# VectorE's copy of the transposed probabilities moved ahead of the rope additions in a two-layer transformer kernel

### Which function is being tuned?

```python
x = L0_attn_x                                   # (4, 512, 256) float32
xn = layernorm(x)
x = x + L0_attn(xn) + L0_moe(xn)                # first layer
xn = layernorm(x)
x = x + L1_attn(xn) + L1_ffn(xn)                # second layer

# L0_attn, 16 heads of 128, causal
q, k, v = heads(x @ Wq), heads(x @ Wk), heads(x @ Wv)
q, k = rope(q), rope(k)
attn = softmax(where(causal, -1e30, q @ k.T / sqrt(128)))
out = concat_heads(attn @ v) @ Wo
# L0_moe: softmax router over 64 experts, top 6, up to 64 tokens each,
#   silu(x @ Wg) * (x @ Wu) @ Wd per expert, weighted sum, plus a shared expert
# L1_attn: 16 heads of 16, scores to the 4th power; L1_ffn: ternary weights, gelu
```

### What was edited?

In VectorE's part of `attend` the copy of PSUM bank 4 to `pT`, with its two waits, moves up. It stood behind the two rope additions, the shared expert's addition, the routing work of iteration 0 (`inner_chores`) and the first half of `combine_tile`; it now stands ahead of all of these, just behind the first addition of outputs. Everything else keeps its order.

```diff
                 if j % 2 and (inner or g >= 5):
                     add_outputs(g, j, 0, combine)
+                if inner or 2 <= g <= STEPS + 1:
+                    dve.wait_ge(pT_ps, 3 * (g - 2) + 2)
+                    need(dve, ctx_ps, g - 2)
+                    v.tensor_copy(pT[:, 512:1024], ps[:, 4 * 512:5 * 512]).then_inc(pT_dve, 1)
                 if project:
                     for n, (t, s) in enumerate(((qr, qs), (kr, ks))):
                         dve.wait_ge(scaled, 2 * g + n + 1)
                         dve.wait_ge(crossed, 2 * g + n + 1)
                         v.tensor_tensor(t[:], t[:], s[:], ALU.add).then_inc(roped, 1)
...
                 if isinstance(i, int) and (i, j) in inner_chores:
                     inner_chores[i, j]()
                 if combine and g > PER * COMBINE_AT:
                     combine_tile(g - 1 - PER * COMBINE_AT, g - 4, range(TOPK // 2))
-                if inner or 2 <= g <= STEPS + 1:
-                    dve.wait_ge(pT_ps, 3 * (g - 2) + 2)
-                    need(dve, ctx_ps, g - 2)
-                    v.tensor_copy(pT[:, 512:1024], ps[:, 4 * 512:5 * 512]).then_inc(pT_dve, 1)
                 point(i, j, 4)
```

### Where does the old version spend its time?

The page is one execution under the profiler, slowest core; times in us unless marked ns, Lnnn a source line. Parts: engine busy times, 40 slices in busy tenths (PEclk is TensorE's granted clock), DMA queues, the critical chain, the costliest instruction groups (busy, mean ns, idle before and its releaser), DMA issues.

```text
span 1484.3 us, 22382 instructions
## 1 busy us (share of the span) xinstructions
PE 1241.9 (84%) x7624; PEld 919.2 (62%) x7624; DVE 917.0 (62%) x1512; ACT 663.8 (45%) x1391; POOL 705.8 (48%) x719
## 2 busy tenths in 40 slices
PE   3978869999999999999999958887574869788785
PEld 3756657777777777777887746565443555545552
DVE  5479955555565565566777647777355564656454
ACT  2332234545445454445444535554321737475551
POOL 1245844544544454453433668778432624343223
PEclk9889889999999999999999989999786888889795
DMA  6000022211211221210020121345320000000001
GB/s 230 1 1 1 2 76 66 79 47 53 91 66 50 74 69 47 91 52 11 1 86 0 44 66 49 46 58 76 37 26 11 1 1 1 1 1 1 0 2 57
DMA packets 27791, 62.04 MB, mean 42 GB/s; under 512 B 5586, under 2 KB 12243, under 8 KB 27315
## 3 DMA queue, kind: packets, MB, share of 16 engines
q1 hardware_dynamic: 18690, 38.58, 7.7%
q0 software_dynamic: 7712, 20.98, 7.5%
q10 hardware_dynamic: 1296, 1.36, 0.3%
HBM read 52.51 MB, written 8.39 MB: 41 GB/s over the span
## 4 chain that ended last, share of the span: by engine, by line
PE 22%; DVE 10%; POOL 8%; issue 7%; ACT 6%; DMA 1%; POOLq 0%; DVEq 0%; ACTq 0%
POOL grow L483 3%; PE ps L1593 2%; PE ps L1574 2%; PE ps L1284 2%; POOL pr L499 2%; PE ps L1286 2%; PE ps L1285 2%; DVE sq L1164 2%; PE ps L1409 2%; PE ps L1423 2%; PE ps L1480 2%; DVE acc L946 1%; PE ps L1544 1%; PE ps L1545 1%; ACT sq L714 1%
## 5 line engine op out<-in xcount | busy, mean ns | idle before, releaser
L499 POOL TENSOR_SCALAR pr<-pr,rl 128x128 f32<-128x128 f32 (+3 forms) x256 | 219.4, 871 | 1.0 <-DVE rl L976 0.9
L1480 PE MATMUL ps<-pT,vt 128*128 128x512 f32 (+3 forms) x512 | 159.6, 451 | 70.3 <-DVE pT L1004 68.5
L492 POOL TENSOR_TENSOR qs<-qs,rope_q 128x512 f32<-128x512 f32 x64 | 83.1, 1299 | 256.7 <-ACT qs L659 242.7
L646 ACT ACTIVATE pr<-ps,nmax 128x128 f32<-128x128 f32 (+3 forms) x256 | 132.3, 524 | 144.0 <-DVE nmax L961 130.2
L1423 PE MATMUL ps<-kr,qr 128*128 128x128 f32 (+3 forms) x512 | 186.9, 489 | 0.0
L1480 PEld LDWEIGHTS ps<-pT,vt 128*128 128x128 f32 x512 | 96.3, 197 | 131.5 <-DVE pT L1004 75.3
L679 ACT COPY ctxT<-ps 128x512 f32<-128x512 f32 x64 | 37.5, 586 | 251.8 <-PE ps L1480 251.8
L961 DVE TENSOR_REDUCE nmax<-ps 128x1 f32<-128x128 f32 (+3 forms) x256 | 115.2, 485 | 45.3 <-PE ps L1424 40.8
L1409 PE MATMUL ps<-wo,ctxT 128*128 128x256 f32 x512 | 132.9, 405 | 8.2 <-DVE acc L938 7.5
L569 POOL TENSOR_SCALAR_AFFINE_SELECT sq<-sq 128x512 f32<-128x512 f32 (+1 forms) x48 | 51.9, 1081 | 170.0 <-ACT sq L714 170.0
L971 DVE TENSOR_TENSOR qr<-ps,rope_q 128x512 f32<-128x512 f32 x64 | 44.1, 689 | 132.3 <-PE ps L1286 59.9
(11 more groups left out here) (215 smaller groups left out, 3017.0 us busy)
## 6 DMA issues: line engine op xcount, KB each, us to landing
wgu<-in_wgu SPq DMA_DIRECT2D x32, 384.0 KB, 3.3
wraw<-in_wqkv SPq DMA_DIRECT2D x9, 768.0 KB, 4.4
wdn<-in_wdn SPq DMA_DIRECT2D x32, 192.0 KB, 3.3
expert_rows<-eo POOLq DMA_DIRECT2D x32, 128.0 KB, 3.0
acc<-in_x SPq DMA_DIRECT2D x4, 512.0 KB, 5.9
xn_rows<-xn SPq DMA_DIRECT2D x4, 512.0 KB, 3.4
wo<-in_wo SPq DMA_DIRECT2D x8, 256.0 KB, 2.6
grow<-expert_rows,slot_now POOLq DMA_INDIRECT x96, 3.8
```

The source lines that it names most:

```text
L492: nc.gpsimd.tensor_tensor(t[:], t[:], table[:, 1, :], ALU.mult).then_inc(crossed, 1)
L499: nc.gpsimd.tensor_scalar(row, row, rl[:, qb:qb + 1], 1.0, ALU.mult, ALU.mult).then_inc(norm_rdy, 1)
L646: nc.scalar.activation(pr[(j - 1) % 2][:, c:c + n], ps[:, 3 * 512 + c:3 * 512 + c + n], ACT.Exp, bias=nmax[:, qb:qb + 1], accum_out=lsum[: ...
L1480: last = mm(bank(7, kb * P, S), unit_v[:, kb, hh * HD:(hh + 1) * HD], pT[:, c:c + w], start=n == 0, stop=n == 3)
```

### How long did it take before?

| | |
|---|---|
| median of three runs | 1489.16 us |
| the profiled execution, its time | 1485.99 us |
| its span | 1484.3 us |
| PE busy | 1241.9 us (84%) |
| DVE (VectorE) busy | 917.0 us (62%) |
| POOL (GpSimd) busy | 705.8 us (48%) |
| ACT (ScalarE) busy | 663.8 us (45%) |
| mean granted TensorE clock | 0.911 |
| VectorE's copy to `pT` | 64 times, median 0.680 us, from 72.5 to 1101.5 us |

### What was predicted before the run?

TensorE was taken to bound the expert steps, VectorE's work before the row maxima the combine steps. Gains of 8, 2 and 1 us sum to 11; 1489 minus 11 is 1478, forecast 1479 us, range 1472 to 1487.

### Faster or slower?

Slower: a run takes 0.73% more time than it did.

The changed kernel takes 1499.3 us (median of 8 runs, 1496.86 to 1506.85), the kernel before 1489.58 us beside it (8 runs, 1482.72 to 1494.81). The ratio is 1.0073, interval 1.0048 to 1.0098: slower by 7 to 15 us. The ratios in this document leave out one run that fell in the chip's slower state, of the kernel with the copy moved in the shared steps alone, and are not the quotients of the medians beside them, from which they differ by up to 0.3%. The profiled executions have spans of 1484.3 us before and 1496.5 us after.

A forecast was written before the change was run, and what follows sets the result against it.

The forecast's parts named there:

- the 32 expert steps: Steps from 306 to 810 us, TensorE busy 488.0 of 504 us; moving the copy there was counted as zero gain.
- The combine steps: Sixteen steps: 1 us gain for each of eight without weight work, 8 us; 2 us for the eight with it.
- idle time ahead of the row maxima: In combine steps without weight work, VectorE's wait for TensorE's scores, 0.53 us and a little more between maxima, comes off.
- TensorE's wait for the copy: 35.5 us in ten waits between 920 and 1110 us, claimed to be mostly not on the path.
- The term for the additions: In even combine steps the first rope addition runs later, undisturbed by GpSimd: 0.54 us less, 1.22 against 0.68 us.
- The routing steps: Routing steps at the start of the kernel, allowed a gain of 1 us.
- The way to the other side: Even expert steps: rope additions and expert gating stand behind the waiting copy; reaching the down projection would give 1500 us.
- The 20 us in it: Cost if that delay reached the down projection in 16 expert steps, less the 10 us won.

### Why was the prediction wrong?

- **The main cause, which the prediction didn't have.** It said that a copy moved inside the 32 expert steps is worth nothing there, since TensorE is busy 488.0 of 504 us. About the order of the work that fits what was measured: with the copy moved up in these steps alone the kernel took 1491.41 us against 1488.37, ratio 0.9997 (0.9967 to 1.0026). But the change also took one waiting instruction out of VectorE's program ahead of the loop over these steps, and with the loop's code one instruction earlier VectorE stood idle 5.75, 6.02 and 6.21 us at the three returns to the loop's start, waiting for nothing that the profile shows. Before the change there was no idle time there. The two steps around each return took 12.1 us more in all (111.1 instead of 99.1), and this is the main cause of the slowdown of 9.7 us. Three runs show it from both sides. With only step 2's copy moved, which also shortens that code by one instruction, the kernel took 1504.52 us against 1490.64, with the same idle times. With all copies moved but that one it took 1489.72 us against 1490.64, without them. With all copies moved and one useless reciprocal put in ahead of the loop it took 1486.31 us against 1488.37, again without them. In the traces of all six kernels without the idle times these steps took 94.8 to 99.1 us together, in the two with them 110.2 and 111.1.
- **What the idle time is.** The profile's queue for instructions moved 63 packets and 0.51 MB where the idle times are, and 47 or 48 packets and 0.39 MB in every kernel without them. Of the fifteen packets more, three fall at each return, where six were moved instead of three, and two in the course of each round. The profile doesn't say which engine a packet is for; that VectorE fetched its loop's code again is inferred from when they come. The Trainium skill ("Runtime: NRT & Kernel Launch", section "Instruction fetch mechanics") says that most engines keep two blocks of 256 instructions, and that a taken branch to a place outside them has to wait for a fetch by DMA. The traces agree as far as they go: a fetch at the return, and a loop of 316 instructions, which two such blocks hold or don't by where it begins. That a border of a block lies just at this loop's start was not measured.
- **Why a return costs 3 to 5 us and not 6.** The returns took 3.1, 4.3 and 4.7 us more than before. ScalarE, which takes the exponentials after VectorE's row maxima, had idle times of its own there before the change (5.15, 4.21 and 4.34 us, ended by nothing shown), beside which part of VectorE's now lies: at the second return the exponentials begin 7.46 us after VectorE's last instruction of the round instead of 4.18, so 3.3 us late and not 6. TensorE's clock adds to it. At the second return TensorE was idle 2.66 and 2.26 us, and from 459.05 to 465.9 us its granted clock was 0.50, the lower of its two levels (1.2 GHz). Over the steps around the three returns the mean granted clock was 0.91, 0.91 and 0.86, before the change 0.95 each time, and TensorE was busy 96.6 us instead of 91.7 with the same products. This part varies from trace to trace: without VectorE's idle times such a stretch took 30.7 to 31.2 us at a granted clock of 1.00 and 34.5 to 34.6 at 0.90.
- **The combine steps: the gain is real.** The prediction counted 10 us for the 16 steps in which the experts' rows are combined, from idle time ahead of the row maxima and from a rope addition lengthened beside GpSimd's work. With the copy moved there alone the kernel took 1482.57 us against 1490.64, ratio 0.9936, so 5.5 to 13.4 us less. That TensorE's wait for the copy was mostly not on the path was right: 68.5 us of it went, and 31.0 us of waiting for the second rope addition came. The idle time ahead of the maxima went too, and by more than the sum counted: from step 48 to 63 it fell from 9.5 to 1.0 us in the changed kernel. But most of it came back as waits elsewhere, as all idle time of VectorE in these steps fell from 90.2 to 86.9 us only. The term for the additions was mis-sized as well. In the even steps they got shorter, as forecast (in one from 1.22 to 0.68 us), 2.6 us in all; in the odd ones, which the sum left out, they now run beside other work of GpSimd and got 4.3 us longer (in one from 1.63 to 2.23 us for the two), so that the 32 additions took 34.1 us instead of 32.5. The one trace of the changed kernel shows 2.8 us of gain from step 48 to 63, that of the kernel with the copy moved there alone 4.7.
- **The shared steps were left out of the sum.** In the eight steps of the shared expert the prediction looked for work between the transposes and the copy, and not for a reader behind the work that the copy would pass. There the copy comes up before its transposes are done (waits of 1.9 us), and the shared expert's addition behind it frees a bank for which TensorE then waits. The steps 41 to 48 took 122.03 us instead of 115.04. All four traced kernels with the copy moved in these steps took 122.0 to 122.2 us for them, all four without 115.0. The total with the copy moved there alone, 1498.19 us against 1490.64 with a ratio of 1.0023 (0.9986 to 1.0059), is too scattered to show it.
- **The routing steps.** The prediction allowed a gain of 1 us in the routing steps at the start; from step 2 to 8 the trace shows a loss of 0.8 us. From step 2 to 5 it won 4.3 us, from 5 to 8 it lost 5.1: at 185 us TensorE waited 1.96 us instead of 1.09 for a one-hot table behind the moved copy, and the eight products after it took 3.83 us instead of 2.40, at a granted clock of 0.50 from 186 to 189 us where it had been 1.00. The kernel with the useless reciprocal has the same order and 135.8 us from step 2 to 8, the changed one 135.95; the four that leave these steps alone have 134.9 to 135.3. No run isolates it.
- **The way to the other side.** It named the expert gating behind a waiting copy as the danger, for 1500 us (its terms add up to 1499). The 20 us in it had no row behind them. The time came out there by luck and not by that way: the run with the expert steps alone shows no such loss. A mechanism of that kind did act, in the shared steps, which the prediction didn't look at.

In sum, by the traces: returns +12.1, shared steps +7.0, combine steps -2.8, together +16.3 us, where the spans differ by 12.2 us. The rest lies mostly behind step 63, where the changed kernel took 402.8 us to the end and the one before 410.0. The four kernels that leave the copy alone from step 48 on took 410.0 to 410.6 us there. Of the four with it moved, which do the same work in the same order there, three took 402.5 to 404.9 us and one 413.6. So the change may have a gain of some 7 us in that stretch that the prediction didn't have either; its cause stays open, and one trace in four lacks it.

### What carries over to other kernels?

A change to the instructions ahead of a loop can move the whole loop's code, so after every change compare the idle time at each return of each engine and the packets of the instruction queue before a difference is put down to the order of the work. If they differ, put one instruction in or take one out ahead of the loop and time again: here that decided 1% of the kernel. When an operation is moved up, look at what stands behind it at its new place and who reads that: the gain of the one who waits for it is paid by the readers of all that it passes, if it has to wait itself.

### What did the runs show of the hardware?

- One instruction more or less ahead of a loop of 316 instructions on VectorE decided between no idle time at the returns and 5.65 to 6.21 us at each, seen six times in two kernels, and not in the kernel before nor in the five others whose loop begins where it did there. With the idle times the profile's instruction queue moved 15 packets and 0.12 MB more, so about 8 KB each: six packets instead of three around each return, and two more in each round between.
- In the steps around the three returns TensorE's granted clock stood at 0.50 (1.2 GHz) for 23.9 us in all in each of the two kernels with VectorE's idle times there, and for 3.4 to 10.2 us in the six without. At the second return of the changed kernel TensorE had been idle for 2.66 and 2.26 us when or just before it fell. So an idle time of another engine was paid in part through TensorE's clock.
- A rope addition for q on VectorE (128x512, both operands and the result in SBUF) took 0.68 us at least and up to 1.85 us in the changed kernel, while VectorE's copy out of PSUM took 0.68 to 0.69 us wherever it stood. The 32 rope additions of the changed kernel beside which GpSimd did nothing took 0.68 to 0.69 us, and all longer ones had GpSimd at work beside them. The Trainium skill ("SBUF — State Buffer", section "Who interferes with whom") says that a VectorE instruction with two inputs in SBUF contends with a GpSimd instruction that reads SBUF. The rows fit that in part: in an odd combine step GpSimd's scaling of the probabilities began at 1023.20 us and the addition from 1023.87 us took 1.23 us, but in an even one both additions (from 1038.64 us) took 0.68 us though that scaling had begun at 1038.69 us.
